# Nine tiles of gathered rows moved from GpSimd's indirect copies to row-by-row copies issued by SyncE, in a graph layer on one core

### Which function is being tuned?

```python
h   = relu(layernorm(x))                                   # 6250 x 256
xf  = layernorm(h @ ntm_w.T + ntm_b) * norm_g + norm_b     # 6250 x 128
cat = concat(xf[src], xf[dst], edge_attr @ rtm_w.T + rtm_b)
m   = gelu(layernorm(cat @ l1_w.T + l1_b)) @ l2_w.T + l2_b # per edge
out = x + segment_sum(m, dst) @ mtn_w.T                    # 6250 x 256
```

### What was edited?

In nine groups (15, 25, 37, 47, 57, 69, 79, 89 and 99) GpSimd gathers seven tiles in place of eight. The 128 rows of the eighth tile are copied by SyncE, one row of 512 bytes to a copy, into one of two new buffers (`row_s`). SyncE does 24 such rows at the end of its work for each pair, for the first 48 pairs, in three batches of eight: it loads eight indices into registers, then issues eight copies with a register's value as the address. The indices of a tile come by a copy of their own, one tile ahead. VectorE adds the second half of such a group in two instructions: three tiles from `gath`, one from `row_s`. SyncE also waits for the last stores of `p_table` ahead of the edge stage, as GpSimd did and does.

```diff
@@ -80,6 +80,11 @@
                ("T", 2, 3, 1), ("Y", 2, 4, 0), ("P", 2, 4, 1), ("T", 3, 5, 0), ("Y", 3, 5, 1), ("P", 3, 6, 0)]
 PLACES = {(6 * k + p, place): (work, 4 * k + i) for k in range(len(VIRTUAL)) for work, i, p, place in PART_PLACES}
 RELU_PAIRS = {6 * k + p: 4 * k + i for k in range(len(VIRTUAL)) for i, p in enumerate((0, 1, 2, 4))}
+
+
+ROWS_A_PAIR, ROW_TILES = 24, 9
+ROW_GROUPS = [2 * ((P * (j + 1) - 1) // ROWS_A_PAIR + 2) + 1 for j in range(ROW_TILES)]
+assert ROW_GROUPS[-1] < GROUPS - 1 and not set(ROW_GROUPS) & set(VIRTUAL)
 assert NODES + WIN <= TABLE_ROWS and WINDOWS * WIN <= TABLE_ROWS
 
 RSQRT_MAGIC = 0x5F3759DF
@@ -117,7 +122,10 @@
         cols = sb("cols", [P, 8])
         lng_b = sb("lng_b", [P, FEAT])
         lnb_b = sb("lnb_b", [P, FEAT])
-        l2b_b = sb("l2b_b", [WIN, FEAT])
+        l2b_all = sb("l2b_all", [P, FEAT])
+        l2b_b = l2b_all[0:WIN, :]
+        row_i = l2b_all[RBF_ROW:RBF_ROW + 2, :].bitcast(I32)
+        row_s = sb("row_s", [P, 2, FEAT])
         counts = sb("counts", [WIN, 4])
         diag = sb("diag", [WIN, 2, WIN])
         ntm_t = sb("ntm_t", [P, 2, FEAT])
@@ -266,6 +274,8 @@
                      gather_turn, sum_ready, ssum_ready, nt_step, norm_step, z_ready, gelu_ready, agg_ready,
                      sums_copied, msg_ready, agg_added, diag_ready]
 
+        row_i_in = [sem("row_i_in0"), sem("row_i_in1")]
+        rows_in = [sem("rows_in0"), sem("rows_in1")]
         all_src_in = sem("all_src_in")
         v_src_in = sem("v_src_in")
         x_v_in = [sem(f"x_v_in{k}") for k in range(len(VIRTUAL))]
@@ -377,11 +387,11 @@
             for u in range(UNITS - 2, UNITS):
                 unit(u, u % 2)
 
-        def gathered_by(g, results):
+        def gathered_by(g, a, results):
 
             if not results:
                 return HALF * slot_loaded(g // 2, g // 2 % 2)
-            return 16 * HALF * sum(n not in VIRTUAL for n in range(g % 4, g + 1, 4))
+            return 16 * sum(HALF - (a == 1 and n in ROW_GROUPS) for n in range(g % 4, g + 1, 4) if n not in VIRTUAL)
 
         def parts_done(p, place):
 
@@ -406,6 +416,33 @@
             sp.dma_start(src_s[:, par, :], src[bass.ds(p, 1), :, :].rearrange("a p t -> (a p) t"))\
               .then_inc(src_in[par], 16)
 
+        def row_sources(sp, j):
+
+            g = ROW_GROUPS[j]
+            with nc.allow_non_contiguous_dma(reason="one index per edge"):
+                sp.dma_start(row_i[j % 2:j % 2 + 1, :],
+                             src[g // 2:g // 2 + 1, :, 2 * GT - 1:2 * GT].rearrange("a p t -> (a t) p"))\
+                  .then_inc(row_i_in[j % 2], 16)
+
+        def rows(sp, p):
+
+            for n in range(ROWS_A_PAIR * p, min(ROWS_A_PAIR * (p + 1), P * ROW_TILES), 8):
+                j, row = divmod(n, P)
+                if row == 0:
+                    if j == 0:
+                        row_sources(sp, 0)
+                    if j + 1 < ROW_TILES:
+                        row_sources(sp, j + 1)
+                    sp.wait_ge(row_i_in[j % 2], 16 * (j // 2 + 1))
+
+                    if j >= 2:
+                        sp.wait_ge(sum_ready, 2 * ROW_GROUPS[j - 2] + 2)
+                _, starts = nc.values_load_multi_w_load_instructions(
+                    row_i[j % 2:j % 2 + 1, row:row + 8], engines=[mybir.EngineType.SP], min_val=0, max_val=NODES - 1)
+                for k, start in enumerate(starts):
+                    sp.dma_start(row_s[row + k:row + k + 1, j % 2, :], p_table[bass.ds(start, 1), :])\
+                      .then_inc(rows_in[j % 2], 16)
+
         def pass_sync(sp, results=False):
 
             def loads(g, h, warm):
@@ -432,6 +469,8 @@
                     load_x_unit(sp, p - UNIT_LAG, 1 - par, 0)
                 if results and later(p, UNIT_LAG + 2):
                     store_unit(sp, p - UNIT_LAG - 2, 1 - par, 0)
+                if results:
+                    rows(sp, p)
 
             if not results:
                 sources(sp, 0, 0)
@@ -458,7 +497,7 @@
 
                     pool.sem_inc(gather_turn, 1)
                     for t in range(GT):
-                        if last and g * GT + t >= REAL_TILES:
+                        if last and g * GT + t >= REAL_TILES or results and t == GT - 1 and g in ROW_GROUPS:
                             continue
                         pool.indirect_dma_start(
                             out=gath[:, par, h, t, :], out_offset=None, in_=p_table,
@@ -529,11 +568,20 @@
                     t = slice(a * HALF, (a + 1) * HALF)
                     unread = EDGE_TILES - REAL_TILES if isinstance(p, int) and (p, h, a) == (PAIRS - 1, 1, 1) else 0
                     dve.wait_ge(gathered[par][h][a],
-                                (gathered_by(g, True) if results else HALF * slot_loaded(p, par)) - 16 * unread)
-                    nc.vector.tensor_tensor(
+                                (gathered_by(g, a, True) if results else HALF * slot_loaded(p, par)) - 16 * unread)
+                    by_row = results and a == 1 and g in ROW_GROUPS
+                    if by_row:
+                        t = slice(HALF, GT - 1)
+                    ins = nc.vector.tensor_tensor(
                         z[:, par, h, t, :],
                         pre_ps[:, h, :].rearrange("p (t f) -> p t f", t=GT)[:, t, :],
-                        gath[:, par, h, t, :], ALU.add).then_inc(sum_ready, 1)
+                        gath[:, par, h, t, :], ALU.add)
+                    if by_row:
+                        j = ROW_GROUPS.index(g)
+                        dve.wait_ge(rows_in[j % 2], 16 * P * (j // 2 + 1))
+                        ins = nc.vector.tensor_tensor(z[:, par, h, GT - 1, :], pre_ps[:, h, (GT - 1) * FEAT:GROUP],
+                                                      row_s[:, j % 2, :], ALU.add)
+                    ins.then_inc(sum_ready, 1)
 
             def rstd_step(p, par, h, n):
 
@@ -929,7 +977,7 @@
                     for a in range(2):
 
                         unread = EDGE_TILES - REAL_TILES if par == h == a == 1 else 0
-                        pool.wait_ge(gathered[par][h][a], gathered_by(GROUPS - 4 + 2 * par + h, True) - 16 * unread)
+                        pool.wait_ge(gathered[par][h][a], gathered_by(GROUPS - 4 + 2 * par + h, a, True) - 16 * unread)
                         pool.dma_reset(range(gathered[par][h][a].num, gathered[par][h][a].num + 1))
                         pool.sem_clear(gathered[par][h][a])
             pool.sem_inc(gathers_reset, 1)
@@ -1372,6 +1420,8 @@
                 sp.wait_ge(idx_done, 2)
                 sp.wait_ge(consts, N_CONSTS)
                 sp.wait_ge(w_done, N_WEIGHTS)
+                for slot in range(2):
+                    sp.wait_ge(p_out[slot], stored(last_of(slot), slot))
                 pass_sync(sp, results=True)
                 missed_passes(sp, pass_sync, results_again_sync)
                 results_stored(sp)
```

### What does the profiler show before the change?

The page is one execution under the profiler, slowest core; times in us unless marked ns, Lnnn a source line. Parts: engine busy times, 40 slices in busy tenths (PEclk is TensorE's granted clock), DMA queues, the critical chain, the costliest instruction groups (busy, mean ns, idle before and its releaser), DMA issues.

```text
span 1088.6 us, 21505 instructions
## 1 busy us (share of the span) xinstructions
PE 886.0 (81%) x5667; PEld 825.9 (76%) x5667; DVE 894.2 (82%) x3356; ACT 663.4 (61%) x2616; POOL 788.8 (72%) x845
## 2 busy tenths in 40 slices
PE   5995577887888788779897988888988888887874
PEld 3885476886888787769787887788877787787773
DVE  7876588788888888888988898889888978887884
ACT  3883554655766576657665667566656665666452
POOL 7774777777777777777777777777777777777750
PEclk9996768667787688866867687768677867777765
DMA  9974222323232323222323232223332323232220
GB/s 245 282 236 126 73 74 82 84 82 90 77 97 83 89 83 92 83 82 83 96 78 89 85 89 84 89 86 87 84 89 85 89 84 88 86 88 85 86 66 20
DMA packets 85546, 105.36 MB, mean 97 GB/s; under 512 B 27045, under 2 KB 67641, under 8 KB 85417
## 3 DMA queue, kind: packets, MB, share of 16 engines
q0 software_dynamic: 27616, 58.71, 19.1%
q1 hardware_dynamic: 56696, 45.01, 14.3%
q10 hardware_dynamic: 1104, 0.18, 0.1%
HBM read 90.95 MB, written 12.88 MB: 95 GB/s over the span
## 4 chain that ended last, share of the span: by engine, by line
POOL 54%; issue 20%; DVE 12%; PE 9%; DMA 2%; ACT 2%; DVEq 0%; SPq 0%; POOLq 0%; ACTq 0%
POOL gath L463 54%; DVE z L579 4%; PE agg_ps L1092 2%; DVE z L588 2%; PE pre_ps L1119 2%; PE agg_ps L831 2%; ACT gel L708 1%; DMA gath<-p_table,src_all 1%; PE agg_ps L1125 1%; PE oht_ps L1104 1%; DVE nt L566 1%; DVE z L533 1%; DVE nt L564 1%; DVE nt L562 1%; DMA onehot<-in_l_w 0%
## 5 line engine op out<-in xcount | busy, mean ns | idle before, releaser
L463 POOL DMA_INDIRECT gath<-p_table,src_all x767 | 724.0, 944 | 243.2 <-issue 230.4
L831 PEld LDWEIGHTS agg_ps<-onehot,gel 128*128 128x128 f32 x1664 | 258.5, 238 | 51.0 <-ACT gel L719 23.8
L831 PE MATMUL agg_ps<-onehot,gel 128*128 128x80 f32 x1664 | 267.2, 324 | 35.1 <-ACT gel L719 28.7
L719 ACT ACTIVATE gel<-z 128x512 f32<-128x512 f32 x208 | 130.9, 630 | 257.9 <-DVE z L588 255.5
L579 DVE SCALAR_TENSOR_TENSOR z<-z,nt,agg_ps 128x128 f32<-128x128 f32 x832 | 255.7, 341 | 1.9
L708 ACT ACTIVATE gel<-z 128x128 f32<-128x128 f32 x832 | 244.1, 299 | 20.4 <-DVE z L533 19.5
L818 PE MATMUL pre_ps<-win_q,edge_t 128*128 128x128 f32 x1664 | 244.7, 315 | 7.0 <-ACT edge_t L687 5.0
L818 PEld LDWEIGHTS pre_ps<-win_q,edge_t 128*128 128x128 f32 x1664 | 238.1, 231 | 8.6 <-ACT edge_t L687 8.6
L533 DVE TENSOR_TENSOR z<-pre_ps,gath 128x512 f32<-128x512 f32 x192 | 125.4, 681 | 104.4 <-DMA gath<-p_table,src_all 101.5
L708 ACT ACTIVATION_READ_ACCUMULATOR gel<-z 128x1 f32 x832 | 159.5, 192 | 0.0
L588 DVE TENSOR_TENSOR z<-z,agg_ps 128x512 f32<-128x512 f32 x208 | 142.7, 686 | 3.6
(11 more groups left out here) (118 smaller groups left out, 1027.7 us busy)
## 6 DMA issues: line engine op xcount, KB each, us to landing
edge_t<-in_rbf_t SPq DMA_DIRECT2D x104, 128.0 KB
gath<-p_table,src_all POOLq DMA_INDIRECT x767
x_u<-in_x SPq DMA_DIRECT2D x51, 121.0 KB
out<-out_u SPq DMA_DIRECT2D x51, 121.0 KB
x_s<-in_x SPq DMA_DIRECT2D x12, 512.0 KB, 6.4
win_q<-q_table SPq DMA_DIRECT2D x104, 40.0 KB
p_table<-gel SPq DMA_DIRECT2D x12, 256.0 KB, 4.2
q_table<-gel SPq DMA_DIRECT2D x12, 256.0 KB
```

The lines of the kernel that those rows point to most:

```text
L463: pool.indirect_dma_start(out=gath[:, par, h, t, :], out_offset=None, in_=p_table, in_offset=bass.IndirectOffsetOnAxis(ap=(src_all[:, g * ...
L719: nc.scalar.activation(gel[:, h, t, :], z[:, par, h, t, :], ACT.Gelu)\
L831: ins = nc.tensor.matmul(win_ps[:, h, 0:WIN], gel[:, h, t, :], onehot[:, slot, t, :], start=(t == 0 and h == 0), stop=(t == GT - 1), skip_ ...
```

### How fast was the old version?

| what | value |
|---|---|
| time, median of 3 | 1093.26 us (1092.73 to 1095.37) |
| the profiled execution | 1090.49 us, span 1088.6 us |
| busy, share of the span | PE 81%, PEld 76%, DVE 82%, ACT 61%, POOL 72% |
| mean granted TensorE clock | 0.755 of full speed |
| chain that ended last, by engine | POOL 54%, issue 20%, DVE 12%, PE 9%, DMA 2%, ACT 2% |
| copies | 105.36 MB in 85,546 packets, mean 97 GB/s |

### What happened to the run time?

New time over old: 1.204, so slower.

With the change the kernel takes 1316.53 us (median of 4, 1315.11 to 1317.27), beside 1092.99 us for the kernel before (median of 4). The ratio is 1.204, with a 95% interval of 1.202 to 1.206: slower by about 224 us. In the kernel after, L440 reads eight indices into registers, L443 issues a row copy, L449 reads a group's window start, L453 and L455 issue its edge features and its window of `q_table`, L340 and L346 a unit of `x` and of results; L502 is the gathers, L575 the addition of gathered rows, L866 the product that needs the window.

What follows compares the result with a forecast made beforehand. GpSimd, issuing gathers one behind another, was taken to bound the kernel; nine fewer give 1093.3 - 11.2 = 1082.1 us, with the additions and SyncE's added work hidden in waits. Forecast 1082.5 us, range 1079 to 1092 us.

Steps and rivals of the forecast that it cites:

- GpSimd sets the pace of the kernel before: GpSimd's 767 gathers, one each 1.249 us, bound the kernel; taking nine off gains 9 x 1.249 = 11.2 us.
- the nine additions on VectorE that were split in two: On VectorE, nine short added additions, a few hundred nanoseconds each, hidden by its 101.5 us of waits for gathered rows.
- 24 row copies: On SyncE, 24 rows a pair, 0.51 us between starts where an address is worked out: about 8 to 12 us.
- SyncE's other work: SyncE's work in a pair besides row copies and index readings, entered as 4.1 us in the slower case's sum.
- reading the indices: On SyncE, three readings of indices a pair, put at 0.9 us each, the gap between groups' copies: 3 us.
- The way to the other side: Slower case: a row costs 0.55 us or more, SyncE needs 20.1 us a pair, about 1175 us; slower had chance 0.18.
- the rows fit into SyncE's free time: On SyncE, rows of 8 to 12 us plus 3 us of readings fit, narrowly, into 14.3 us of waits a pair.

### Why was the prediction wrong?

The prediction said 1082.5 us, 11 us faster; the kernel took 1316.5 us. The main cause is the time that SyncE needs to issue its work: 23.2 us a pair (two groups of eight tiles), against the 18.4 us that GpSimd's gathers took for one before (956.5 us over 52 pairs). It had to read 24 indices into registers and issue 24 copies beside its old work, and it fell behind in each of the 48 pairs that bring rows. 48 x (23.2 - 18.4) is 230 us, and the kernel lost 224. TensorE waited 425.7 us for windows of `q_table` that SyncE issued late, beside 2.0 us before; that is more than the loss, as TensorE had stood idle for 19% of the span before, too. With the tests of the indices' limits left out and every copy kept, the kernel took 1080.17 us, so it was that issue time and not the copies' traffic. Nor was it TensorE's clock, whose mean was 0.780 of full speed with the change and 0.755 before.

Point by point:

- That GpSimd sets the pace of the kernel before, so that nine gathers are worth 9 x 1.249 = 11.2 us: right. With the nine gathers left out and nothing done for them, the kernel took 1080.15 us beside 1091.54, 11.4 us less.
- That the nine additions on VectorE that were split in two hide in its waits: right; the same run has them, and its gain is whole.
- That 24 row copies would take SyncE 8 to 12 us a pair: right, 9.4 us, 0.41 us from one copy to the next.
- That SyncE's other work is about 4.1 us a pair: right, 4.0 us.
- **The step that failed: reading the indices.** It was put at 3 x 0.9 = 2.8 us a pair, from the gap in which SyncE read *one* index for a window. It took 9.8 us. A load of eight took 0.78 us at the median, against 0.27 us for one, and behind it came eight range tests, one for each index, 0.25 us apart: about 2 us more in each batch of eight. With the tests left out the three readings took 3.6 us, so the tests are some 6.2 us of the 9.8. The sum of 9.4 + 2.8 + 4.0 = 16.2 us would have fitted into 18.4 us; 9.4 + 9.8 + 4.0 = 23.2 us does not. The rows to see it were there: in the kernel before, the line that reads a window's start had one FUSED_REGOPS of 0.152 us and one SEQ_ASSERT of 0.018 us for each index that it read, so the gap of 0.9 us held a part that goes with the number of indices.
- The way to the other side that the prediction named, SyncE setting the pace itself, is what happened. It counted a dearer load of eight registers into the price of a row (0.55 us), left the readings at 2.8 us, and came to 20.1 us a pair and 1175 us. The row copies were as cheap as forecast; copies and readings together came to 0.80 us a row.
- That the rows fit into SyncE's free time, "if narrowly": not so by the forecast's own bounds. 12 us for the rows and 3 us for the readings are 15 us, more than the 14.3 us that were free in a pair. A chance of 0.18 for slower was low for that.

The size also follows from where the excess falls. As long as SyncE had free time in a pair, its added work did not show in the kernel's time: with 16 rows beside a pair and six tiles in place of nine, the range tests in place, SyncE needed 16.7 us a pair and the kernel took 1084.80 us, faster than before by what its six gathers fewer are worth (6 x 1.249 = 7.5 us; measured 6.7). At 23.2 us the excess was paid in every pair that brings rows, as the sum of 230 us beside the loss of 224 us says; where between 17.1 and 23.2 us the loss sets in, no run shows. GpSimd, eased by nine gathers, stood still for 195.6 us until VectorE's additions had freed a buffer.

SyncE's load of one index took 0.262 us at the least in the kernel before, and its load of eight 0.707 us at the least with the change. The Trainium skill (DMA: Bandwidth & Descriptors, Latency and other measured facts) puts a floor of about 600 ns under a `tensor_load`; the load of eight agrees, the load of one does not, and here the measurement decides. With the rows of nine gathers brought by 1,152 copies on SyncE, and SyncE's work brought down to 17.1 us a pair, the gain was 11.4 us, beside 11.2 us for nine gathers on GpSimd. The same page (Rules for kernel authors) says that spreading copies over SP, ACT and GpSimd saves only the sequencer's issue time; the runs agree. They also show its other face, as SyncE's issue time ran out at 23.2 us a pair.

### What carries over to other kernels?

Before moving work to an idle issuing engine, add up its time for one period instruction by instruction, the register loads and the tests of each loaded value included, and set it against the period; the busy times on the page of the profile do not count it. Split an old gap into the parts that come once and the parts that come with each value before multiplying it. Where the bounds of the sum take in the period, the likely outcomes lie far apart: here a gain of 11.4 us with 17.1 us of issue work a period, and a loss of 224 us with 23.2 us.

### What did the runs show that was not expected?

- Testing an index against its limits cost SyncE about 0.25 us each, beside 0.225 us for the issue of the row's copy itself (0.41 us from one copy to the next, with the working out of its address). Leaving the tests out turned 1316.5 us into 1080.2 us.
- Copies of one row of 512 bytes held SyncE for 0.225 us at the median, while the copies of a window and of a group's edge features held it for 0.32 us each.
- 1,152 copies of 512 bytes on the queue that also carries the windows and edge features cost nothing measurable: 1080.17 us with them and 1080.15 us without.
